# Sorting edges and weighting them in a four-block graph network: broadcast loads for the target numbers, one-hots on two engines

**Profiler page.** The page is one execution under the profiler, slowest core; times in us unless marked ns, Lnnn a source line. Parts: engine busy times, 40 slices in busy tenths (PEclk is TensorE's granted clock), DMA queues, the critical chain, the costliest instruction groups (busy, mean ns, idle before and its releaser), DMA issues. The chain is left out here.

```text
span 10858.3 us, 104734 instructions
## 1 busy us (share of the span) xinstructions
PE 7181.9 (66%) x27182; PEld 4207.5 (39%) x27182; DVE 5337.8 (49%) x13641; ACT 2831.8 (26%) x6126; POOL 3975.8 (37%) x3777
## 2 busy tenths in 40 slices
PE   6976878698488467379565745852737726756846
PEld 5973333343444333256343323331313324323334
DVE  5555752222588564501137656456139837653221
ACT  0000012222555133011135422411122216432211
POOL 1665721000177357110223745720118633730021
PEclk9997678799599676689776666665869956668968
DMA  2003310110276333033122334310000023320012
GB/s 63 2 5 90 105 42 8 28 36 35 67 196 195 88 99 101 16 124 122 55 56 86 104 72 131 104 29 7 20 20 0 1 76 87 105 61 7 7 58 75
DMA packets 444264, 701.26 MB, mean 65 GB/s; under 512 B 187464, under 2 KB 289330, under 8 KB 441641
## 3 DMA queue, kind: packets, MB, share of 16 engines
q0 software_dynamic: 179840, 422.48, 14.6%
q1 hardware_dynamic: 211179, 245.67, 6.9%
q10 hardware_dynamic: 52664, 26.40, 1.1%
HBM read 620.15 MB, written 73.79 MB: 64 GB/s over the span
## 5 line engine op out<-in xcount | busy, mean ns | idle before, releaser
L2296 POOL DMA_INDIRECT R<-table,edges x1248 | 1232.0, 987 | 726.1 <-issue 287.7
L2338 DVE TENSOR_TENSOR acc<-acc,PS 125x256 f32 (+4 forms) x2080 | 882.7, 424 | 906.6 <-PE PS L2357 688.5
L2296 POOL DMA_INDIRECT room<-table,edges x832 | 799.0, 960 | 614.7 <-PE PS L2357 436.7
L2357 PE MATMUL PS<-R,hot 128*125 128x256 f32 (+1 forms) x1664 | 810.2, 598 | 216.5 <-DVE hot L2318 80.1
L2357 PE MATMUL PS<-room,hot 128*125 128x264 f32 (+1 forms) x1664 | 763.8, 560 | 248.2 <-ACT room L2312 135.0
L2103 PE MATMUL PS<-S,hotT 125*128 125x100 bf16 (+1 forms) x6240 | 469.6, 243 | 604.5 <-ACT hotT L2157 353.0
L2318 DVE TENSOR_TENSOR hot<-iota,edges 128x125 f32<-128x125 f32 x2496 | 706.1, 284 | 31.3 <-PEq L67 30.5
L2103 PEld LDWEIGHTS PS<-S,hotT 125*128 125x128 bf16 x6240 | 381.6, 126 | 695.5 <-ACT hotT L2157 363.6
L2312 ACT ACTIVATE R<-R,TW 128x128 f32<-128x128 f32 (+1 forms) x1248 | 492.9, 431 | 553.2 <-DMA R<-table,edges 551.8
L2357 PEld LDWEIGHTS PS<-R,hot 128*125 128x125 f32 x1664 | 363.8, 267 | 662.1 <-DVE hot L2318 472.2
L2312 ACT ACTIVATE room<-room,TW 128x64 f32<-128x64 f32 x1664 | 477.8, 339 | 514.5 <-DMA room<-table,edges 512.8
(11 more groups left out here) (694 smaller groups left out, 13507.5 us busy)
## 6 DMA issues: line engine op xcount, KB each, us to landing
rowb<-slo_row SPq DMA_DIRECT2D x260, 250.0 KB
W<-in_L_ffn_W1p SPq DMA_DIRECT2D x24, 1024.0 KB
W<-in_L_ffn_W2p SPq DMA_DIRECT2D x24, 1024.0 KB
R<-table,edges POOLq DMA_INDIRECT x1248, 2.8
W<-in_L_ffn_w SPq DMA_DIRECT2D x18, 1024.0 KB
g<-gate_rows SPq DMA_DIRECT2D x9, 1568.0 KB
room<-table,edges POOLq DMA_INDIRECT x832, 2.8
hib<-hi_mask ACTq DMA_DIRECT2D x260, 50.0 KB, 4.5
```

The costliest lines, as they stand in the source:

```text
L2296: pool.indirect_dma_start(self.R[:, u, 0:self.W], None, self.table[:, :], bass.IndirectOffsetOnAxis(ap=self.G.edges[:, g, 0:1], axis=0)).t ...
L2338: v.tensor_tensor(to, to, self.G.PS[0:P, k, 0:self.WH], ALU.add).then_inc(self.put, 1)
L2357: mm = pe.matmul(self.G.PS[0:P, k, 0:self.WH], self.hot[g % HOT][:, :], self.R[:, u, :], start=True, stop=True)
```

**Old kernel.**

| what | us |
|---|---|
| median of 3 runs (lowest to highest) | 10844.92 (10844.36 to 10846.89) |
| the profiled execution, own time; its span | 10860.01; 10858.3 |
| sort: start of the first of the 98 steps | 169.2 |
| sort: one of the 98 steps, from one spread to the next | 6.07 |
| sort: first and last scatter start | 223.5 and 805.0 |
| weights with 4 heads, first pass: first and last one-hot start | 2720.2 and 2943.7 |
| weights with 1 head, first pass: first and last matmul start | 3682.5 and 3845.3 |
| aggregation of the wide pass: first and last matmul start | 2983.0 and 3553.3 |
| one-hot of 512 columns on VectorE (1 head), median | 0.352 |
| 125-column one-hot on VectorE in the sort's steps, four in a row | about 0.74 |
| DMA share and GB/s: 4 heads (2760 to 2940 us), 1 head (3690 to 3840 us), wide aggregation (3000 to 3500 us), sort (200 to 700 us) | 0.26 and 79; 0.47 and 140; 0.70 and 196; 0.03 and 2 |

**Computes.**

```python
N, E, D = 3125, 50000, 256
edge_index = jnp.stack([src, dst])
# four blocks; each adds a graph layer, a mixing layer and a feed-forward layer to x.
# The attention part of a graph layer (five such passes; 4 heads in three, 1 head in two):
s_src = jnp.sum(proj * gat_a_src, -1)                # [N, heads]
s_tgt = jnp.sum(proj * gat_a_tgt, -1)
e = leaky_relu(s_src[src] + s_tgt[tgt], 0.2)
exp_e = jnp.exp(e - jnp.max(e))
denom = segment_sum(exp_e, tgt, num_segments=n)
attn = exp_e / (denom[tgt] + 1e-16)
agg = segment_sum(proj[src] * attn[:, :, None], tgt, num_segments=n)
```

**Patch.** In the sort, the target numbers are written once as a row to DRAM and come back as 98 broadcast loads of 512 numbers to 128 partitions (256 KB each, a ring of four), in place of four matmuls a step; the one-hots of four columns (of 28 in the first loop) are one tensor_tensor with broadcast operands in place of one tensor_scalar a column; the running counts are four matmuls of falling width in place of ten.
In the weight stages, a row buffer is released by the one-hots that read it, not by the product two stages later; rows are issued two ahead of the masks, and both go through SyncE's queue; with four heads the even one-hots are made by VectorE in one instruction and the odd ones by ScalarE in two.
In the wide aggregation, VectorE scales one head and ScalarE three, where it was two and two.

```diff
--- before.py
+++ after.py
@@ -1654,6 +1654,8 @@
         ranks, base, place = [s.sb(x, [128, F]) for x in ("ranks", "base", "place")]
         place_i, tile_i = s.sb("place_i", [128, F], I32), s.sb("tile_i", [128, FB], I32)
         low_f, tile_f = s.sb("low_f", [128, FB]), s.sb("tile_f", [128, FB])
+        near, lo_b = [s.sb(f"near{j}", [128, 512]) for j in range(4)], s.sb("lo_b", [128, 2, F], BF16)
+        near_got, row_stored = [s.sem(f"near{j}") for j in range(4)], s.sem("row_stored")
         junk, junk2 = s.sb("junk", [128, 4, 128]), s.sb("junk2", [128, 4, T])
         late = s.sb("late", [128, 2])
         spare_i, spare, bad, none = s.sb("spare_i", [P, T], I32), s.sb("spare", [P, T]), s.sb("bad", [P, T]), s.sb("none", [P, T])
@@ -1661,8 +1663,8 @@
         low_i = s.sb("low_i", [P, T], I32)
         made, loaded, filled, turned, steps, hot, tallied, deg, summed = [s.sem(x) for x in (
             "made", "loaded", "filled", "turned", "steps", "hot", "tallied", "deg", "summed")]
-        spread, hotT_mm, hotT_out, cnt_made, ranked, looked, based, dst_hot, src_hot, counted, src_done, placed = [s.sem(x) for x in (
-            "spread", "hotT_mm", "hotT_out", "cnt_made", "ranked", "looked", "based", "dst_hot", "src_hot", "counted", "src_done",
+        hotT_mm, hotT_out, cnt_made, ranked, looked, based, dst_hot, src_hot, counted, src_done, placed = [s.sem(x) for x in (
+            "hotT_mm", "hotT_out", "cnt_made", "ranked", "looked", "based", "dst_hot", "src_hot", "counted", "src_done",
             "placed")]
         scattered, fetched, src_hi_made, place_steps = [s.sem(x) for x in ("scattered", "fetched", "src_hi_made", "place_steps")]
         chosen = s.sem("chosen")
@@ -1679,14 +1681,23 @@
                     sp.dma_start(raw[0:6, j, 3, :], I[name][whole:whole + 768].rearrange("(r p) -> r p", p=128)).then_inc(loaded, 16)
                     sp.dma_start(raw[6:7, j, 3, 0:E - whole - 768],
                                  I[name][whole + 768:E].rearrange("(r p) -> r p", r=1)).then_inc(loaded, 16)
+                sp.wait_ge(steps, 1)
+                whole = 128 * 128 * 3
+                sp.dma_start(G.dst_row[0:whole].rearrange("(g r p) -> r g p", r=128, p=128), val[:, 1, 0:3, :]).then_inc(row_stored, 16)
+                sp.dma_start(G.dst_row[whole:F * 128].rearrange("(r p) -> r p", p=128), val[0:F - 384, 1, 3, :]).then_inc(row_stored, 16)
                 sp.dma_start(G.noise[:, :], I["node_vec"].rearrange("(t p) -> p t", p=P)).then_inc(vectors, 16)
                 for i, name in enumerate(VECTORS):
                     sp.dma_start(G.vectors[:, i, :], blocks(I[name])).then_inc(vectors, 16)
                 sp.wait_ge(made, 3)
                 sp.dma_start(G.sorted[0:ET * 128, :].rearrange("(p j) w -> p j w", p=128), fill[:, :, :]).then_inc(filled, 16)
+                sp.wait_ge(row_stored, 32)
                 sp.wait_ge(nothing_made, 1)
                 for r in range(0, 24 * 384, 512):
                     sp.dma_start(G.slots[r:r + 512, :].rearrange("(p a) d -> p (a d)", p=128), nothing[:, :]).then_inc(cleared, 16)
+                for q in range(NQ):
+                    if q >= 4:
+                        sp.wait_ge(ranked, q - 3)
+                    sp.dma_start(near[q % 4][:, :], over(G.dst_row[512 * q:512 * q + 512], 128)).then_inc(near_got[q % 4], 16)
                 sp.wait_ge(scattered, 16 * FE)
                 sp.dma_start(G.edges[:, :, :], G.sorted[0:ET * 128, :].rearrange("(p j) w -> p j w", p=128)).then_inc(fetched, 16)
                 sp.wait_ge(fetched, 16)
@@ -1743,12 +1754,6 @@
                     mm.then_inc(looked, 1)
 
                 for q in range(NQ):
-                    if q >= 2:
-                        pe.wait_ge(ranked, q - 1)
-                    for j in range(4):
-                        mm = pe.matmul(PS[:, 3 + q % 2, ts(j, 128)], col[:, 1, 4 * q + j:4 * q + j + 1].to_broadcast([128, 128]),
-                                       G.ident[:, :], start=True, stop=True)
-                    mm.then_inc(spread, 1)
                     pe.wait_ge(dst_hot, q + 1)
                     if q >= 2:
                         pe.wait_ge(hotT_out, q - 1)
@@ -1756,10 +1761,9 @@
                         mm = pe.matmul(PS[0:P, 6 + q % 2, ts(j, 128)], dst_lo[:, q % 2, j, :], G.ident_b[:, :], start=True, stop=True)
                     mm.then_inc(hotT_mm, 1)
                     pe.wait_ge(cnt_made, q + 1)
-                    for j in range(4):
-                        for i in range(j + 1):
-                            mm = pe.matmul(PS[0:P, 0, ts(j, T)], dst_lo[:, q % 2, i, :], oh_hi[:, 4 * q + i, :],
-                                           start=(i == 0), stop=(i == j))
+                    for i in range(4):
+                        mm = pe.matmul(PS[0:P, 0, i * T:4 * T], dst_lo[:, q % 2, i, :],
+                                       oh_hi[:, 4 * q + i:4 * q + i + 1, :].to_broadcast([128, 4 - i, T]), start=(i == 0), stop=(i == 3))
                     mm.then_inc(counted, 1)
                     pe.wait_ge(src_hot, q + 1)
                     pe.wait_ge(src_hi_made, q // GB + 1)
@@ -1793,15 +1797,14 @@
                 c(v.tensor_scalar(hi[:, :, :], hi[:, :, :], -MAGIC, None, ALU.add))
                 c(v.scalar_tensor_tensor(out=lo[:, :, :], in0=hi[:, :, :], scalar=-float(P), in1=col[:, :, :],
                                          op0=ALU.mult, op1=ALU.add))
+                c(v.tensor_copy(lo_b[:, :, :], lo[:, :, :]))
                 c(v.tensor_tensor(oh_hi[:, :, :], G.iota[:, 0:T].unsqueeze(1).to_broadcast([128, F, T]),
                                   hi[:, 1, :].unsqueeze(2).to_broadcast([128, F, T]), ALU.is_equal))
                 for k in range(NBATCH):
                     if k >= 2:
                         v.wait_ge(tallied, k - 1)
-                    for f in range(FB):
-                        n = k * FB + f
-                        ins = v.tensor_scalar(oh[k % 2][:, f, :], G.iota_b[:, :], lo[:, 1, n:n + 1], None, ALU.is_equal)
-                    ins.then_inc(hot, 1)
+                    v.tensor_tensor(oh[k % 2][:, :, :], G.iota_b[:, :].unsqueeze(1).to_broadcast([128, FB, P]),
+                                    lo_b[:, 1, k * FB:(k + 1) * FB].unsqueeze(2).to_broadcast([128, FB, P]), ALU.is_equal).then_inc(hot, 1)
                     if k == 0:
                         c(v.memset(rows[:, :, :], 0))
                         c(v.tensor_copy(rows[:, :, 0], col[:, 0, :]))
@@ -1859,20 +1862,19 @@
                     if q >= 2:
                         v.wait_ge(hotT_mm, q - 1)
                         v.wait_ge(counted, q - 1)
-                    for j in range(4):
-                        ins = v.tensor_scalar(dst_lo[:, q % 2, j, :], G.iota_b[:, :], lo[:, 1, 4 * q + j:4 * q + j + 1], None, ALU.is_equal)
-                    ins.then_inc(dst_hot, 1)
+                    four = G.iota_b[:, :].unsqueeze(1).to_broadcast([128, 4, P])
+                    v.tensor_tensor(dst_lo[:, q % 2, :, :], four, lo_b[:, 1, 4 * q:4 * q + 4].unsqueeze(2).to_broadcast([128, 4, P]),
+                                    ALU.is_equal).then_inc(dst_hot, 1)
                     if q >= 2:
                         v.wait_ge(src_done, q - 1)
-                    for j in range(4):
-                        ins = v.tensor_scalar(src_lo[:, q % 2, j, :], G.iota_b[:, :], lo[:, 0, 4 * q + j:4 * q + j + 1], None, ALU.is_equal)
-                    ins.then_inc(src_hot, 1)
-                    v.wait_ge(spread, q + 1)
+                    v.tensor_tensor(src_lo[:, q % 2, :, :], four, lo_b[:, 0, 4 * q:4 * q + 4].unsqueeze(2).to_broadcast([128, 4, P]),
+                                    ALU.is_equal).then_inc(src_hot, 1)
+                    v.wait_ge(near_got[q % 4], 16 * (q // 4 + 1))
                     if q >= 1:
                         v.wait_ge(ranked, q)
                     for j in range(4):
                         f = 4 * q + j
-                        ins = v.scalar_tensor_tensor(out=junk[:, j, :], in0=PS[:, 3 + q % 2, ts(j, 128)], scalar=col[:, 1, f:f + 1],
+                        ins = v.scalar_tensor_tensor(out=junk[:, j, :], in0=near[q % 4][:, ts(j, 128)], scalar=col[:, 1, f:f + 1],
                                                      in1=G.after[:, :], op0=ALU.is_equal, op1=ALU.mult, accum_out=ranks[:, f:f + 1])
                     ins.then_inc(ranked, 1)
                     v.wait_ge(counted, q + 1)
@@ -2048,6 +2050,7 @@
         one, top, wide = s.sb("one", [TT, 1]), s.sb("top", [1, 1]), s.sb("wide", [TT, 1])
         got, got_hi = [[s.sem(f"{x}{j}") for j in range(RR)] for x in ("got", "got_hi")]
         far, apart = s.sb("far", [P, 512], BF16) if H > 1 else None, s.sem("apart")
+        hot_odd = s.sem("hot_odd")
         split, hot, gathered, taken, summed, steps, dmoved, dgot, dload, zturned, tail, ready, rows_done, exp_done, back, out = [
```

(55 more changed lines are left out.)

**Estimate beforehand.** Limits were to pass from TensorE to GpSimd in the sort and from ScalarE to VectorE in four-head stages, with GpSimd's gathers bounding wide aggregation; 110 + 84 + 12 + 20 = 226 us less gave 10,620 us, range 10,550 to 10,710.

**Outcome.** The edit saved 2.5% of the run time.

The changed kernel took 10571.61 us (median of 4, 10567.52 to 10576.0) against 10845.9 us before: a ratio of 0.9745, 95% interval 0.9733 to 0.9757, or 274 us less. Its profiled execution took 10567.5 us, 292.5 us less than that of before, which lay 14 us above its own median.

What follows compares the result with a forecast made beforehand.

Steps and rivals of the forecast that it cites:

- Four-head weight stages: Three passes of four-head weights: about 94 steps gain, 28 us a pass, 84 us less in all.
- a wait once in two steps: Four-head stages before: ScalarE's two activations a step, 1.35 us, with this wait make a pair of steps 3.70 us.
- The pair of steps there: Four-head stages after: VectorE's four operations of 0.57 us and a one-hot of 0.35 us, about 2.85 us with gaps.
- no longer hide: Four-head stages: VectorE's scans would stop being hidden once VectorE sets the pace; 28 us a pass taken as gain.
- The step that VectorE would set the pace: Four-head stages: after the change VectorE, not ScalarE, is the limit, at about 2.85 us with gaps.
- Sort: Sort: steps under 4 us instead of 6.07, last scatter ends near 695 us instead of 806, 110 us less.
- the limit would pass from TensorE's 98 steps: Sort: GpSimd is the next limit; its scatters run back to back after the first group, first at about 195 us.
- the forecast's 501 us for 391: Sort: GpSimd's 391 scatters cost 377.5 us busy and 123.3 us of issue, 501 us.
- Wide aggregation: Wide aggregation: GpSimd's gathers, 1.04 us plus 0.3 us of issue, take 1.33 us a tile against 1.38, 20 us less.
- One-head weight stages: One-head passes: they gain only where rows are late, 6 us each, 12 us less.
- The way to the other side: Sort: 98 broadcasts, one in 8 us, pace it; last scatter near 980 us, kernel 10,900 us; slower had chance 0.04.

**Why the prediction was right, and where its steps were off.**

The forecast was 10,620 us (10,550 to 10,710), faster; the kernel took 10571.6 us against 10845.9 us. The direction and the range held. Of its four terms two were far off, and in opposite directions, which helped the range to hold: with the four-head stages as measured and the other three terms as forecast, the sum would have been 10,545 us, just outside.

**Four-head weight stages: forecast 84 us less, measured 159 us less.** This is the main cause of the outcome, and the prediction named only its surface, "a wait once in two steps". The wait was ScalarE's: between its one-hots (two instructions each, Abs, then Relu) it issued the mask loads, and each issue first waited until VectorE's product (scores times mask) had freed a buffer. Timeline of the kernel before:

```profile
2802.24 0.57 DVE L2189 TENSOR_TENSOR prod<-PS,hib 128x400 f32<-128x400 f32 x1 [1.05 <-PE PS L2103]
...
2802.84 0.33 ACTq L2145 DMA_DIRECT2D hib<-hi_mask  x1
...
2803.28 0.72 ACT L2152 ACTIVATE far<-rowb,minus_pidx 125x512 bf16<-125x512 bf16 x1 [0.84 <-DVE prod L2189]
...
2804.03 0.63 ACT L2157 ACTIVATE hotT<-far 125x512 bf16<-125x512 bf16 x1
```

That closed a loop (product, issue, Abs, Relu, matmuls, product), and whenever VectorE ran its scans (running maxima over the edges), ScalarE stood still as well. With the mask issues alone moved to SyncE in the kernel before, the three stages went from 779.3 to 670.0 us and the kernel from 10846.3 to 10735.6 us, 110.7 of the 274 us. Rows released by their reader and issued ahead brought the stages to 647.7 us, and the one-hots on two engines, which the prediction took for the whole gain, to 619.9 us: 22 and 28 us (the kernel's own time shows 20 us for the second). The other way round it is as clear: with the masks back on ScalarE and all else changed, the pair of steps took 3.69 us again and the kernel 10690.6 us in one run. The Trainium skill says in "DMA: Bandwidth & Descriptors", section "Anatomy of one DMA — SWDGE (gpsimd) path", that any semaphore wait of a DMA happens on the issuing sequencer before dispatch. By that rule the trace agrees: ScalarE waited 141.8 us for products in the first stage with the masks on its queue, and started an Abs every 1.47 us without them.

**The pair of steps there: forecast 2.85 us, measured 2.30 us.** The sum took the durations of the rows (0.57 us each) end to end, with gaps added. On VectorE the starts lie 0.48 us apart where no result is waited for, 0.26 us after the 0.34 us one-hot, and 0.60 us apart where the sum reads the product: 2.30 us for four operations and a one-hot. That is 26 us in 47 pairs of each stage. The forecast also took 12 us a stage off because VectorE's scans would "no longer hide"; they had not hidden before either. Each of the three runs of scans inside the loop cost 4.3 us then (intervals of 6.48 us between two Abs instead of 2.22) and costs 5.8 us now (8.08 us for a pair instead of 2.30), under 5 us more in all. The step that VectorE would set the pace, scans included, held in the first stage: busy 121 of 130 us. In the other two stages it was busy 121 of 150 and 115 of 151 us; there some ten of the pairs behind the first fills took 2.8 to 4.1 us, while GpSimd's gathers for the next stage were also running. That these slowed the rows and masks is argued, not tried.

**Sort: forecast 110 us less, measured 78 us less.** That the limit would pass from TensorE's 98 steps (which work out the places of the edges) to GpSimd's scatters was right: the first scatter started at 193.4 us (forecast 195), the steps ran at about 3.8 us, and GpSimd waited for no place after the first. What failed is the scatter's price, taken as unchanged. During the steps one started every 1.41 us, not every 1.28 us as in the forecast's 501 us for 391, and the last at 726.8 us, not 695. Of 85 scatters between 300 and 420 us of the timeline, 27 took over 1.1 us; these overlapped the second one-hot of a step for 0.55 us on average, the others for 0.04 us. They also overlapped the compare more (0.81 against 0.23 us), so the overlap alone does not tell the two apart. With the one-hots made a column at a time again (one tensor operand, and slower on VectorE: 0.74 us in place of 0.67 for four) and the compare left as it was, a scatter started every 1.30 us, the last at 701.4 us, and the kernel took 10548.5 us, 23 us less than the changed one. With the broadcast loads doubled (DMA share 0.26 to 0.70) nothing moved. So the wide one-hot, which saves VectorE time off the path, costs GpSimd time on it.

The Trainium skill describes in "SBUF — State Buffer", section "SBUF: two separate sides", a port pair shared by VectorE and GpSimd as an exclusive lock, which whoever starts first holds for its whole instruction; a VectorE instruction with two SBUF inputs takes it only against a GpSimd operation that reads SBUF. By that rule the trace agrees in part: a scatter that started 0.10 to 0.24 us into the second one-hot took 1.26 to 1.41 us instead of 0.96, but one that started 0.47 to 0.55 us ahead of it, and so was first, took 1.39 to 1.46 us. That this lock is the mechanism, no run here shows; shown is what the form of the one-hots costs.

**Wide aggregation: forecast 20 us less, measured 27 us less.** GpSimd's gathers bound it as said, but the forecast left their own time as it was and let the gaps between them shrink, from 1.38 to 1.33 us a tile. The opposite happened: GpSimd's idle time stayed at 126.1 us, and the gathers fell from 1039 to 982 ns, 23 of the 27 us. So this size came out near by luck. That VectorE's shorter scale (286 ns in place of 419) caused the fall is argued, not tried.

**One-head weight stages: forecast 12 us less, measured none** (366.8 and 366.6 us for both). Here a row buffer is released earlier too, but the masks now stand behind rows in one queue. With the masks issued by ScalarE again, which in these stages makes no one-hots, and the rows still released early, the two stages took 356.8 us, against 363.9 to 369.3 us in the five kernels that release them early with both loads in SyncE's queue. So most of the forecast gain was there, and the shared queue took it away. These are traces of one execution of each kernel, and what in the queue holds the masks up was not tried.

**The way to the other side** was that the 98 broadcast loads of 256 KB would pace the sort. They did not: doubled, they still kept up. Making the spread on TensorE again gave steps of 5.75 us and a kernel of 10599.9 us, so the loads earn 28 us.

**To carry to other kernels.**

A load whose issue waits for a buffer should not stand in the stream of an engine that makes what the consumer of that buffer waits for; look at what the engine stood idle for, and move the issue before adding a second engine. The same move can cost where the engine had nothing else to do: the two one-head stages took 7 to 12 us less with the masks on ScalarE's queue. When a limit passes to another engine, price that engine's instructions beside the new neighbours: an instruction form that is faster on VectorE can lengthen GpSimd's DMA issues. Size a chain of VectorE instructions by the distance between starts in the timeline, not by the durations.

**What the hardware showed that was not expected.**

- An indirect DMA of GpSimd (0.96 us alone) took 1.26 to 1.46 us in 26 of 85 cases (once 1.66), all beside VectorE's 128 x 500 bf16 tensor_tensor with both inputs in SBUF, 1.09 us on average, and 0.99 us on average (91 scatters) where the same one-hots were four tensor_scalar instructions.
- TensorE's granted clock in the four-head stages, 0.51 before between 2760 and 2940 us, was 0.80 in the first one after, and a matmul there 235 instead of 283 ns (0.69 and 0.68 in the other two). Of its two levels (1.2 and 2.4 GHz) it was before at the lower from 2755 to 2905 us, with TensorE busy 88.7 us of that; after, it went to and fro in stretches of 3 to 20 us. TensorE had been busy 5.8 of the 14.7 us before the rise at 2674.7 us, and 5.6 of the 10.2 us before the fall at 2684.9 us. The busy time of TensorE in the stage fell from 122 to 83 us with it, but VectorE was the limit there, and no run tells what the clock alone was worth.
- VectorE's next instruction starts 0.48 us after a 400-element product whose row says 0.56 us, and 0.60 us after it where it waits for the result.
